# A four-layer transformer block on eight cores: weight splits in halves, waits per weight matrix, constants in four stages, and a new instruction order

## The diff under test

The subtraction that makes a piece's low part becomes two instructions of 512 columns each. The up products wait for the last piece of the up matrix alone, and the wait for all pieces moves to the first down product. The constants that GpSimd made in one go after the first statistics become four stages that the scheduler places. The scheduler's model gets one rule: some VectorE stages and GpSimd instructions are not placed at the same time. All three tables are new; 159 identity products stand in them where 186 stood.

```diff
+def up_pieces(site):
+    return sum(a_ < 16 * C for a_, _ in weight_pieces(site))
...
-    "weights": (("scalar", 0.95), ("pool", 2.35)),
+    "weights": (("scalar", 0.95), ("pool", 2.4)),
...
+    "prepare 0": (("pool", 1.25),), "prepare 1": (("pool", 0.95),), "prepare 2": (("pool", 2.05),),
+    "prepare 3": (("pool", 0.75),), ...
...
+TWO_PORTS = ("norm", "turn in mlp", "blocks 0", "context norm", "context keys", "up swiglu", "up gelu", "out mlp")
+STEPS = {"weights": 2, "bias gated": 2, "shift": 2, "stats": 2, "context stats": 2, "selectors": 8, "prepare 0": 2,
+         "prepare 1": 2, "prepare 2": 4, "prepare 3": 3}
...
+                if engine == "vector" and self.two_ports[part[0]] and on_pool[0] <= at < on_pool[1]:
+                    at = min(on_pool[1], on_pool[0] + on_pool[2] * math.ceil((at - on_pool[0]) / on_pool[2] - 1e-6))
+                if engine == "pool":
+                    at = max(at, on_vector)
...
-                    add(who, f"up {kind}", needs=turned + [("weights", si, n - 1)] + last_core_values(si),
+                    add(who, f"up {kind}", needs=turned + [("weights", si, up_pieces(s) - 1)] + last_core_values(si),
...
-                            needs=[("up", si, u, m) for m in down_blocks(i) if m % step == 0] +
+                            needs=[("weights", si, n - 1)] + [("up", si, u, m) for m in down_blocks(i) if m % step == 0] +
...
-            def prepare():
+            def prepare(i):
...
-                    if (si, u, t) == (0, 0, TT - 1):
-                        prepare()
+                if what == "prepare":
+                    prepare(k[0])
...
-                    gp.tensor_tensor(wL[:, a_:b_], wM[:, a_:b_], wH[:, a_:b_].bitcast(F32), ALU.subtract) \
+                    mid = (a_ + b_) // 2
+                    gp.tensor_tensor(wL[:, a_:mid], wM[:, a_:mid], wH[:, a_:mid].bitcast(F32), ALU.subtract) \
+                        .then_inc(pool.sem, pool.mark(("weights half low", name, a_)))
+                    gp.tensor_tensor(wL[:, mid:b_], wM[:, mid:b_], wH[:, mid:b_].bitcast(F32), ALU.subtract) \
...
-                    pe.wait_ge(pool.sem, pool.at(("weights split", name)))
+                    pe.wait_ge(pool.sem, pool.at(("weights low", name, weight_pieces(s)[up_pieces(s) - 1][0])))
...
+                        if piece == 0:
+                            pe.wait_ge(pool.sem, pool.at(("weights split", name)))
```

More of the change, by code:

```diff
@@ L14 @@
+import math
 from contextlib import ExitStack
@@ L669 @@
-KEEP_BUSY = {("gate", "self0", 15): 1, ("gate", "self0", 2): 1, ("gate", "self0", 21): 2,
-             ("mod columns", "self0", "late", 0): 7, ("mod columns", "self0", "late", 2): 4,
-             ("mods", "self0", "late", 1): 10, ("out", "self0", 0, 1): 1, ("output", "self0", 0, 1): 2,
[13 rows of a table removed]
-             ("context turn", "cross2"): 1, ("output", "cross2", 0, 0): 2, ("probs", "cross2", 0, 0, 3): 2,
-             ("probs", "cross2", 1, 0, 0): 3, ("probs", "cross2", 1, 0, 1): 1, ("probs", "cross2", 1, 0, 2): 1,
-             ("split", "cross2", 1, 0): 1, ("values", "cross2", 1, 0, 1): 3, ("back", "self3", 0): 3,
-             ("core split", "self3", 0, 3): 1, ("core values", "self3", 0, 0, 0): 2,
-             ("gather", "self3", 0, "q", 2): 1, ("gather", "self3", 1, "k", 2): 2, ("raw core", "self3", 0, 0, 3): 1,
-             ("raw maxima", "self3", 0, 1, 3): 2, ("raw maxima", "self3", 0, 2, 2): 1, ("context turn", "cross3"): 1,
[4 rows of a table removed]
+AHEAD = {("bias", "self0", 0): 233.4, ("bias", "self0", 1): 24.6, ("blocks", "self0", 1): -212.6,
+         ("exp", "self0", 0): -285.2, ("exp", "self0", 1): -5730.1, ("gate", "self0", 15): 914.6,
+         ("gate", "self0", 18): -46.9, ("gate", "self0", 2): 208.4, ("gate", "self0", 21): 101.1,
+         ("gate", "self0", 5): -253.7, ("gate", "self0", 8): 54.5, ("gate weights", "self0"): -152.6,
+         ("k", "self0", 0): 10.1, ("k", "self0", 1): 29.6, ("load", "self0"): 24, ("load context", "self0"): -82.7,
+         ("load mods", "self0", "early"): 265, ("load mods", "self0", "late"): 366.9, ("load x", "self0", 0): -12,
+         ("mod columns", "self0", "early"): -1373.5, ("mod columns", "self0", "late"): 1514.5,
+         ("mods", "self0", "early"): -9852.3, ("mods", "self0", "late"): -11637, ("norm", "self0", 0): -240,
[9 rows of a table added]
+         ("bias", "cross0", 0): -63.6, ("bias", "cross0", 1): -111, ("context keys", "cross0"): -7.3,
+         ("context turn", "cross0"): -1059.9, ("context values", "cross0"): -576.8, ("exp", "cross0", 0): -291.5,
+         ("exp", "cross0", 1): -341.4, ("gate weights", "cross0"): -29.8, ("load", "cross0"): 84.3,
[16 rows of a table added]
+         ("context keys", "cross1"): -192.1, ("context norm", "cross1"): 2.1, ("context stats", "cross1"): -334.9,
+         ("context values", "cross1"): -287.9, ("exp", "cross1", 0): -438.8, ("exp", "cross1", 1): -47.9,
[10 rows of a table added]
+         ("core split", "self2", 0): -20.3, ("core split", "self2", 1): 172, ("core values", "self2", 0): -164.5,
+         ("core values", "self2", 1): 108.3, ("gate weights", "self2"): 1026.6, ("gather", "self2", 0): -879.8,
+         ("gather", "self2", 1): 129.9, ("k", "self2", 0): -66.7, ("k", "self2", 1): 29.1, ("load", "self2"): -309,
+         ("maxima", "self2", 0): -37.9, ("maxima", "self2", 1): 50.7, ("maxima rows", "self2", 0): 1625,
+         ("maxima rows", "self2", 1): 2969.8, ("norm", "self2", 0): -1.6, ("norm", "self2", 1): 39.7,
+         ("out", "self2", 0): -3106.8, ("out", "self2", 1): -33.7, ("q", "self2", 0): -258, ("q", "self2", 1): -50.2,
+         ("raw core", "self2", 0): 2584.9, ("raw core", "self2", 1): 429.3, ("raw maxima", "self2", 0): 7295.7,
+         ("raw maxima", "self2", 1): 2653.1, ("selectors", "self2"): -381.9, ("stats", "self2", 1): 81.6,
+         ("turn in", "self2", 0): 173.1, ("turn in", "self2", 1): -659.1, ("v", "self2", 1): -2084.8,
+         ("bias", "cross2", 0): 13.7, ("bias", "cross2", 1): -173.7, ("context keys", "cross2"): -191.9,
+         ("context norm", "cross2"): 451.9, ("context stats", "cross2"): 124.1, ("context turn", "cross2"): -374.5,
+         ("context values", "cross2"): -77.1, ("exp", "cross2", 1): 547.5, ("load", "cross2"): 152.2,
[15 rows of a table added]
+         ("core scores", "self3", 0): -261.9, ("core split", "self3", 0): 8.6, ("core values", "self3", 0): -3669.9,
+         ("gate weights", "self3"): -39.8, ("gather", "self3", 0): -1209.6, ("k", "self3", 0): -385.1,
+         ("k", "self3", 1): 218.3, ("load", "self3"): 96, ("maxima", "self3", 0): 425.8,
+         ("maxima rows", "self3", 0): 1137.8, ("norm", "self3", 0): -105.7, ("norm", "self3", 1): -196.7,
+         ("out", "self3", 0): 211.2, ("q", "self3", 0): -32.3, ("raw core", "self3", 0): -3.9,
+         ("raw maxima", "self3", 0): 761.5, ("stats", "self3", 0): 1030.3, ("stats", "self3", 1): 305.6,
+         ("turn in", "self3", 0): -0.3, ("v", "self3", 0): -1625.9, ("v", "self3", 1): -498.7,
+         ("bias", "cross3", 0): 1.1, ("context keys", "cross3"): 146.7, ("context turn", "cross3"): 25.6,
[8 rows of a table added]
@@ new lines @@
+AHEAD_ALONE = {("bias", "self0", 1): -6.4, ("blocks", "self0", 0, 0): 1.5, ("blocks", "self0", 0, 1): -36.2,
[4 rows of a table added]
+               ("load", "self0"): 78.2, ("load mods", "self0", "early", 0): 1.7,
+               ("load mods", "self0", "late", 1): -8.1, ("load mods", "self0", "late", 3): -6.2,
+               ("load x", "self0", 0): -54.4, ("mod columns", "self0", "early", 0): -186.9,
+               ("mod columns", "self0", "late", 0): -12.6, ("mod columns", "self0", "late", 1): -29.6,
+               ("mod columns", "self0", "late", 3): -199.6, ("mods", "self0", "early", 0): 52.3,
+               ("mods", "self0", "early", 1): 7.9, ("mods", "self0", "late", 0): -25.1,
+               ("mods", "self0", "late", 1): -36.6, ("mods", "self0", "late", 2): 7.9,
[27 rows of a table added]
+               ("context keys", "cross0"): -7.8, ("context turn", "cross0"): -59.3,
+               ("context values", "cross0"): 118, ("exp", "cross0", 0, 0, 0): -64, ("exp", "cross0", 0, 0, 1): -4.4,
+               ("exp", "cross0", 0, 0, 3): -47.6, ("exp", "cross0", 1, 0, 1): -2.4, ("exp", "cross0", 1, 0, 3): 29.3,
+               ("gate weights", "cross0"): -37.8, ("load", "cross0"): 4.8, ("norm", "cross0", 0, 0): 16.1,
[43 rows of a table added]
+               ("bias", "cross1", 1): -3.2, ("context keys", "cross1"): 30.9, ("context stats", "cross1"): 63.8,
+               ("context turn", "cross1"): -195.8, ("context values", "cross1"): -71, ("exp", "cross1", 0, 0, 1): 38,
[19 rows of a table added]
+               ("core scores", "self2", 0, 0, 1, 0): 5.5, ("core scores", "self2", 0, 0, 1, 1): 8.8,
+               ("core scores", "self2", 0, 0, 2, 0): 1.5, ("core scores", "self2", 0, 0, 2, 1): -14.4,
+               ("core scores", "self2", 0, 0, 3, 0): -5.1, ("core scores", "self2", 0, 0, 3, 1): 7.7,
```

(148 more changed lines are left out.)

181 lines of the change are left out of this document (16 added, 165 removed), and 514 rows, old and new, of tables (AHEAD, AHEAD_ALONE, KEEP_BUSY).

## What the kernel has to compute

```python
# layer 0
h = _self_attn(_ln(x) * (1 + sc_msa) + sh_msa, ...)    # windows of 128 rows, shifted by 64
x = x + h * g_msa
h = _topk_cross_attn(_ln(x) * (1 + sc_mca) + sh_mca, context, ...)   # the 16 best of 64 keys
x = x + h * g_mca
h = silu(a) * b @ w_m2 + b_m2                          # a, b = halves of the up product, hidden 1024
x = x + h * g_mlp
# layer 1: cross attention to 64 context rows
# layer 2: full self attention (512 keys), cross attention, gelu MLP (hidden 1024)
# layer 3: full self attention, cross attention, gelu MLP
```

## Where the time went without the edit

| | before |
|---|---|
| median time | 424.4 us (423.28 to 425.3) |
| profiled execution, its time | 424.73 us |
| span of its slowest core (core 6) | 422.7 us |
| spans of its cores | 412.8 to 422.7 us |
| mean granted TensorE clock of the cores | 0.947 to 0.969 |
| TensorE matmul (PE) busy | 387.1 us, 92% |
| VectorE (DVE) busy | 277.7 us, 66% |
| ScalarE (ACT) busy | 240.3 us, 57% |
| GpSimd (POOL) busy | 138.8 us, 33% |

### Profiler output for the unedited kernel

One profiled execution on the slowest core, in us unless ns is written; L12 is line 12 of the kernel. 1 busy time (PEld: TensorE's weight loads), 2 busy tenths in 40 slices (PEclk: granted clock), 3 DMA queues, 4 the chain that ended last, 5 costly groups with the idle time before them and its releaser, 6 DMA issues. The chain is left out here.

```text
span 422.7 us, 9107 instructions; the slowest of 8 cores (412.8 to 422.7 us)
## 1 busy us (share of the span) xinstructions
PE 387.1 (92%) x3251; PEld 305.2 (72%) x3251; DVE 277.7 (66%) x929; ACT 240.3 (57%) x524; POOL 138.8 (33%) x186
## 2 busy tenths in 40 slices
PE   7999988878799999897999999899999989998896
PEld 6976757666698999686764455687998755446786
DVE  2335529899959797475499994657886596214464
ACT  1299965276355345486447777647633756662551
POOL 6201665685780422775000001033304142002030
PEclk9799989899999999999899999999999995599999
DMA  6994800300000300502100000030302300000000
GB/s 191 321 340 168 287 17 0 126 2 1 2 2 0 126 2 13 199 2 88 38 2 2 4 3 2 2 126 2 126 2 88 125 1 3 3 0 2 2 0 26
DMA packets 8880, 25.85 MB, mean 61 GB/s; under 512 B 930, under 2 KB 4484, under 8 KB 7556
## 3 DMA queue, kind: packets, MB, share of 16 engines
q1 hardware_dynamic: 8836, 25.27, 18.0%
HBM read 24.90 MB, written 0.26 MB: 60 GB/s over the span
## 5 line engine op out<-in xcount | busy, mean ns | idle before, releaser
L1885 DVE TENSOR_REDUCE nm<-pad 128x1 f32<-128x512 f32 x96 | 59.7, 682 | 6.7 <-PE pad L2234 6.5
L1925 PE MATMUL pad<-ident 128*128 128x128 f32 x360 | 58.8, 300 | 3.9 <-POOL ident L1335 1.7
L1400 POOL TENSOR_SCALAR rstd<-mv 128x1 f32<-128x1 f32 x36 | 8.6, 239 | 159.2 <-DVE mv L1728 157.9
L1633 ACT ACTIVATE pr<-pad 128x512 f32<-128x512 f32 x96 | 51.0, 597 | 13.9 <-PE pad L2256 11.3
L1925 PEld LDWEIGHTS pad<-ident 128*128 128x128 f32 x360 | 50.8, 207 | 10.6 <-issue 2.7
L1463 POOL TENSOR_TENSOR wL<-wM,wH 128x1024 fp32r<-128x1024 f32 x14 | 33.2, 2369 | 29.1 <-ACT wH L1611 29.1
L1831 DVE TENSOR_REDUCE mx<-pad 128x8 f32<-128x512 f32 (+1 forms) x36 | 23.6, 683 | 21.4 <-PE pad L2041 11.4
L1993 PE MATMUL pad<-hT,wA 128*128 128x256 f32 (+1 forms) x152 | 35.7, 384 | 1.7 <-ACT hT L1478 1.5
L2273 PE MATMUL pad<-pr,vp 128*32 128x256 f32 x384 | 33.5, 440 | 0.0
L1993 PEld LDWEIGHTS pad<-hT,wA 128*128 128x128 f32 x152 | 27.7, 197 | 6.4 <-ACT hT L1478 2.1
L1478 ACT ACTIVATE hT<-pad,modT 128x256 f32<-128x256 f32 (+1 forms) x32 | 16.0, 554 | 27.1 <-PE pad L1971 18.7
(11 more groups left out here) (154 smaller groups left out, 900.4 us busy)
## 6 DMA issues: line engine op xcount, KB each, us to landing
mod_late<-in_modulations SPq DMA_DIRECT2D x4, 1024.0 KB, 17.3
wM<-in_L_xcond_w_m SPq DMA_DIRECT2D x1, 2048.0 KB, 16.4
wM<-in_L_xcond_W_mlp SPq DMA_DIRECT2D x2, 1024.0 KB, 8.0
wM<-in_L_xcond_fc_w SPq DMA_DIRECT2D x2, 1024.0 KB, 7.9
mod_early<-in_modulations SPq DMA_DIRECT2D x1, 1792.0 KB, 12.5
wM<-in_L_xcond_w_m SPq DMA_DIRECT2D x1, 1024.0 KB, 18.1
wA<-in_L_xcond_w_qkv SPq DMA_DIRECT2D x1, 768.0 KB, 8.5
wA<-in_L_xcond_W_qkv SPq DMA_DIRECT2D x1, 768.0 KB, 4.3
```

The lines of the kernel that those rows point to most:

```text
L1633: act.activation(pr[:, pr_slot[who], :], whole(bank_of[who]), ACT.Exp, scale=SCALE) \
L1885: dve.tensor_reduce(nm[:, n % 2, r, m:m + 1], whole(bank_of[what, si, u, g, r, m]), AX.X, ALU.max, negate=True).then_inc(vector.sem, vecto ...
L1925: mm(whole(bank)[:, 0:P], ident[:, :], ident[:, :], start=True, stop=True)
```

## Expected

TensorE, busy 92% of the span, was taken as the bound. Split 1.5, planner rule 1, waits and constants 0.5, identity products 1 and clock 1 sum to 5 us, less 1 us for new waits: 420.5 us, range 413 to 427.

## Measured

The kernel now needs 3.1% less time.

The changed kernel takes 411.68 us, the median of 4 runs (409.47 to 412.09; a fifth took 412.93), against 424.6 us (423.28 to 425.3, now four runs). The ratio is 0.9694, 95% interval 0.9646 to 0.9743: faster by 3.1%. The profiled execution took 411.4 us, and its slowest core (core 3) has a span of 409.4 us. In most runs behind this one some cores were granted a lower clock for much of the run, so from here on medians over cores count only those whose mean granted clock was above 0.935.

A forecast was written before the change was run, and what follows sets the result against it.

The forecast's parts named there:

- a chance of one in five to keep the clock is worth 2 us: Layer 3's self attention: more identity products ahead might keep the clock, worth 2 us, less 1 us for possible loss elsewhere.
- 1 to 2 us saved: Norms held by a 2.34 us GpSimd subtraction: halves let the norm in halfway and the order avoids overlap, 1 to 2 us.
- about 1 us more: All other norms exceed undisturbed time by some 2.5 us; the planner's new rule was to give about 1 us of it.
- it only allows two splits to move: mlp0: the finer wait frees nothing itself, but lets two splits move behind the top-k stretch; with constants 0 to 1 us.
- 27 fewer identity products, I count 1 us: Identity products at 0.33 us each: 27 fewer are at most 8.8 us, but most fill waits that stay, so 1 us.
- The way to a slower kernel: Fewer identity products in layer 0: clock falls in one more stretch of 10 to 12 us, costing 4 to 5 us, 428 us.

## Afterwards

### Why the prediction missed

I forecast 420.5 us, 413 to 427; the kernel took 411.7 us. The direction held and the size did not: 5 us were summed up (less 1), 12.9 us came. The main cause of the outcome is TensorE's clock in layer 3's self attention. Before, it fell to 1.2 GHz there on every core, for a median of 20.5 us; in the changed kernel seven of eight cores stay at 2.4 GHz, because TensorE multiplies the identity 15 times around the score maxima where it did so 3 times. The stretch from the end of layer 2's MLP to the first product of the last MLP shrank from 95.7 to 87.6 us. With the 15 identity products taken out of the changed kernel and nothing else touched, the stretch was 96.9 us and the clock at half for 27.3 to 30.7 us on all cores; with 15 in place of 3 put into the kernel before, it was 88.5 us, and the cores' median fell by 6.4 us.

**The step that failed: "a chance of one in five to keep the clock is worth 2 us".** The price was read well: about 24 us at the lower level, 9.6 us, against 8.1 us measured; 24 us was the longest fall of a core, and the median was 20.5 us. The mistake was in the chance, and in writing an expected value into a sum that should give the likeliest case. Either the clock stays up, and 8 to 10 us are gained, or it falls as before, and nothing is. The trace before held a hint that I did not weigh: TensorE waited 1.42 us for VectorE just ahead of the fall, and the change put 12 more identity products around that wait while the kernel's total fell from 186 to 159. Whether they would be enough no row before could tell. With the clock kept, my own other terms give 412 to 413 us, the very edge of the range.

**The split, "1 to 2 us saved", was sized too low.** The mechanism was right, seen in the old order: the halves let one norm through at once, TensorE's wait of 2.46 us became 0.21 and 0.78 us, and all its waits for norms fell from 6.3 to 3.2 us. With halves and finer waits alone, mlp0's first up product came 3.5 us earlier and mlp2 ended 5.5 us earlier (307.4 to 301.9 us); the cores' median fell by 5.3 us. Of the 3.5 us, 2.5 us are two shorter waits: 2.46 us became 0.99 us, and an earlier one of 1.63 us, for a norm of 2.44 us that a whole split had held, became one of 0.56 us for ScalarE. The other 2 us, between mlp0's first up product and mlp2's end (193.8 and 191.3 us), go with the clock: five of eight cores before fell to 1.2 GHz for 3.4 us near 200 us and one of six with the halves did, and the old order with whole splits took 190.5 us on the three cores that did not fall there when it had the 15 products. That the halves kept this fall away is not shown. In the new order the halves look to be worth less: with whole splits put back, mlp2 ended 2.5 us later. I counted one pair of norms and priced the others from their mean length, which does not tell which of them TensorE waits for.

**The planner's new rule, "about 1 us more", is not seen.** The changed kernel's norms last 553 ns on average against 542 ns, and TensorE waits 8.4 us for them on core 3 against 6.3 us before (core 6). The new order gave 3.2 us beyond the products and the halves (cores' medians of 407.1 and 403.9 us on one chip). Ahead of mlp0's first up product it is quicker: it has fewer identity products there (25.0 us of records against 30.5 us on core 0) and lets up products start 6.4 us before the last split is ready. From there to the end of mlp2 it is slower, 195.0 against 191.3 us. The early start I had as "it only allows two splits to move", 0 to 1 us together with the constants. Its own share stays open.

**"27 fewer identity products, I count 1 us".** The records fell by 8.1 us (58.8 to 50.7) while TensorE's idle time stayed at 35.4 us, so the waits that they had filled did not simply open. What fewer products were worth by themselves is not shown. The length of 0.33 us each took 360 records for 180 products; for the 200 that the sentence counts it is 0.29 us, and the most that 27 could cost 7.9 us.

**The way to a slower kernel, one more stretch at half clock because layer 0 has fewer identity products, did not come.** Half clock outside layer 3's attention fell too, from a median of about 10.2 us a core to about 5.7 us.

The Trainium skill, TensorE: Matmul & The Clock Gate, What's actually happening, says that activity releases the throttle and that the clock follows how busy TensorE has been. The trace agrees: useless products alone, in the changed kernel and taken out of it, moved the granted clock of 32 us on core 3 between 1.00 and 0.56.

### What to carry to other kernels

A stretch whose granted clock reads 0.5 is priced by the same instruction at either level (eight value products: 1.08 us and 0.64 us), and it is a two-way outcome, to be forecast as one and not as an average. Ask what TensorE does in the microseconds ahead of the fall, and try products without use in the waits there and right behind them first: 12 more of them brought 6.4 us here. A long GpSimd instruction that overlaps VectorE work should be cut where several VectorE instructions on the path would start behind it, and cutting alone may not be enough when they come in a row.

### What the hardware showed

Here each half of a split let only one VectorE instruction through. In the changed kernel two short VectorE instructions, 0.15 and 0.17 us where nothing held them, were each held to the end of a half, and TensorE waited 1.66 us, longer than the 1.42 us before (timeline of core 3):

```profile
333.29 1.26 POOL L1511 TENSOR_TENSOR wL<-wM,wH 128x512 fp32r<-128x512 f32 x1 [0.62 <-ACT wH L1661]
333.52 1.06 DVE L1944 CAST nm_parts<-nm 128x8 fp32r<-128x8 f32 x1
...
334.51 1.26 POOL L1513 TENSOR_TENSOR wL<-wM,wH 128x512 fp32r<-128x512 f32 x1
334.61 1.18 DVE L1947 TENSOR_TENSOR nm_parts<-nm,nm_parts 128x8 fp32r<-128x8 f32 x1
...
335.94 0.27 PE L2294 MATMUL pad<-ident,nm_parts 128*16 128x128 f32 x1 [1.66 <-DVE nm_parts L1947]
336.05 0.61 PE L1975 MATMUL pad<-ident 128*128 128x128 f32 x4
```

The Trainium skill, SBUF — State Buffer, SBUF: two separate sides, calls the port pair of VectorE and GpSimd an exclusive lock that an instruction holds to its end. The rows agree: each VectorE instruction here ends within 0.03 us of the half that it overlaps. So the changed kernel did not keep the clock by a shorter wait. The same wait of 1.66 us stands in the changed kernel, where the clock stays up, and of 1.67 us in the kernel without the products, where it falls; the difference is the work right behind it: 15 identity products, or waits of 0.65 and 1.28 us. And where a fall did begin, the products ended it soon: with whole splits in the changed kernel the clock fell on each of six cores behind this wait, and came back after 3.4 us on each; without the products it took 27.3 us and more.

What the clock does is not the same on every core and in every run. With the 15 products and the halves in the old order seven cores kept it or lost it for at most 3.4 us, and one lost it for 20.5 us; with the halves alone it was half for 6.8 us on one core and 23.9 us on another, with the same order and the same wait. In the old order a fall that began 1.5 to 2.0 us after that wait lasted 23.9 us (four cores, two with whole splits and two with halves), and one that began 2.2 us after it 10.2 us (two cores, one of each). It is no simple order: two cores whose fall began 0.9 us after the wait had 13.7 us of it, and three at 3.4 to 4.0 us had 20.5 us.
